# A routed expert kernel's prologue: K-major token ranks, a shorter slot list, and expert 0 transposed in two separate parts

## The diff under test

- Routing: ids are laid out on the host so that token k*128 + p sits in partition p, column k. The ranks come from two matmuls into one PSUM tile (-1 for later partitions times the one-hot, all ones times the running count), in place of one matmul, an add of its result and a multiply. `base_val` and `k_val` are replaced by one `token_val`, made by GpSimd; 16 list matmuls stand where there were 32. The slot comparisons are three VectorE instructions of four columns each and four columns on ScalarE; GpSimd makes none. Types are fp16 for bf16 and, in `running`, for fp32.
- Expert 0: x is transposed alone, VectorE subtracts x from xprev in row form, and the difference is transposed.
- The first product loops over k outside and f inside, and waits for each half of xk. For expert 0 the transposes of expert 1 stand between the halves.
- The receptance of experts 0 and 1 is two fp32 matmuls of xr in place of six of its high and low parts, without the rounding of xr.
- Twelve pair buffers in place of eight (still eight gathers ahead); the gather of e+8 goes ahead of the residual of e.
- All four copies of x to the output are issued after weight 4; before, one was at the start on ScalarE's queue.
- Warm-up: 6 matmuls of 256 columns after the ranks and 8 of 512 after the list, where there were 10 of 512 in a loop.

```diff
-        POOL_SLOTS, ACT_SLOTS = (4, 8, 13), (5, 10, 15)
-        WARM_ROUNDS, WARM = 2, 5
+        DVE_SLOTS, ACT_SLOTS = (slice(0, 4), slice(4, 8), slice(8, 12)), (12, 13, 14, 15)
+        EARLY_WARM, WARM = 6, 8
...
                 if e == 3:
                     sp.wait_ge(pair_in[1], 16)
+                if e == 4:
+                    sp.wait_ge(pair_in[2], 16)
+                if e == 5:
+                    fill(sp, range(B))
...
+            pool.wait_ge(onehot_ke_done, 1)
+            pool.tensor_tensor(token_val[:, :, :], onehot_ke[:, :, :], n_plus1[:, :, :],
+                               ALU.mult).then_inc(token_val_done, 1)
...
-            nc.vector.tensor_scalar(base_val[:, :, :].rearrange("p k e -> p e k"), onehot[:, :, :],
-                                    p_times_k[:, 0:1], None, ALU.mult).then_inc(slots_ready, 1)
-
-            dve.wait_ge(base_done, 1)
-            link(nc.vector.tensor_tensor(ranked[:, :, :], running[:, :, :],
-                                         ps_base.rearrange("p (e a) -> p e a", a=1).broadcast_to([P, E, K]), ALU.add))
+            nc.vector.tensor_tensor(onehot_ke[:, :, :], *to_ke(etab, tok_low), ALU.is_equal).then_inc(onehot_ke_done, 1)
+
+            dve.wait_ge(onehot_ke_done, 1)
+            dve.wait_ge(ranks_done, 1)
+            link(nc.vector.tensor_tensor(ranked_own[:, :, :], onehot_ke[:, :, :], ps_rank, ALU.mult))
             linked()
...
-            nc.vector.tensor_tensor(k_val[:, :, :].rearrange("p k e -> p e k"), onehot[:, :, :],
-                                    k_plus1[:, :, :], ALU.mult).then_inc(slots_ready, 1)
-            for k in range(K):
-                if k not in POOL_SLOTS + ACT_SLOTS:
-                    nc.vector.tensor_scalar(in_slot[:, k, :], slot_no[:, :], rank[:, k:k + 1], None,
-                                            ALU.is_equal).then_inc(slots_ready, 1)
+            for ks in DVE_SLOTS:
+                n = ks.stop - ks.start
+                nc.vector.tensor_tensor(in_slot[:, ks, :],
+                                        slot_no[:, :].rearrange("p (a c) -> p a c", a=1).broadcast_to([P, n, C]),
+                                        rank[:, ks].rearrange("p (k a) -> p k a", a=1).broadcast_to([P, n, C]),
+                                        ALU.is_equal).then_inc(slots_ready, 1)
...
+            dve.wait_ge(pair_in[0], 16)
+            nc.vector.tensor_tensor(dx0[:, :], pair[0][:, 0:D], pair[0][:, D:2 * D], ALU.subtract).then_inc(dx0_done, 1)
             dve.wait_ge(const_in, 16)
+            dve.wait_ge(xT_done, 1)
+            dve.wait_ge(tr_done, 1)
+            lerp(0, xkT[0], maa_k, xk_done)
+            lerp(0, xrT[0], maa_r, xr_done)
             dve.wait_ge(w_rT_hi_done, 1)
             nc.vector.tensor_tensor(w_rT_lo[:, :], w_rT, w_rT_hi[:, :].bitcast(F32),
                                     ALU.subtract).then_inc(w_rT_lo_done, 1)
+            difference(1)
+            dve.wait_ge(dx_done, 1)
+            lerp(1, xkT[1], maa_k, xk_done)
             rest_w2(0)
-            lerps(0)
-            lerps(1)
-            rest_xr(0)
+            lerp(1, xrT[1], maa_r, xr_done)
+            rest_h(0)
             rest_w2(1)
-            rest_h(0)
-            rest_xr(1)
...
+            def first_half(e, k):
+                w1 = wt[e % WS][:, 0:W2].rearrange("p (k f) -> p k f", k=DK)
+                if k == 0:
+                    pe.wait_ge(w_in[e % WS], 16 * (e // WS + 1))
+                    if e >= 2:
+                        pe.wait_ge(hT_lo_done, e - 1)
+                pe.wait_ge(xk_done, DK * e + k + 1)
+                for f in range(FK):
+                    ins = nc.tensor.matmul(ps_h[e % 2][:, f * C:(f + 1) * C], w1[:, k, f * P:(f + 1) * P],
+                                           xkT[e % 2][:, k * C:(k + 1) * C], start=(k == f == 0),
+                                           stop=(k == DK - 1 and f == FK - 1))
+                if k == DK - 1:
+                    ins.then_inc(h_done, 1)
...
+                if e < R32:
+                    pe.wait_ge(const_in, 16)
+                    pe.wait_ge(xr_done, e + 1)
+                    for k in range(DK):
+                        ins = nc.tensor.matmul(ps_r[e % 2][:, 0:D], xrT[e % 2][:, k * C:(k + 1) * C],
+                                               w_rT[:, k * D:(k + 1) * D], start=(k == 0), stop=(k == DK - 1))
+                    ins.then_inc(r_done, 1)
+                    return
...
-            with pe.Fori(0, WARM_ROUNDS):
-                keep_warm(WARM)
-            transpose(0)
-            keep_warm(2)
+            keep_warm(WARM)
+            transpose_first()
+            keep_warm(1)
+            first_half(0, 0)
             transpose(1)
-            first_product(0)
-            pe.wait_ge(w_rT_lo_done, 1)
+            first_half(0, 1)
             receptance(0)
             first_product(1)
```

More of the change, by code:

```diff
@@ L25 @@
 F32R = mybir.dt.float32r
-BF16 = mybir.dt.bfloat16
+F16 = mybir.dt.float16
 I32 = mybir.dt.int32
@@ L30 @@
 WS = 8
-PS = 8
+PS = 12
+AHEAD = 8
 OS = 4
+R32 = 2
 def build(nc, x, pairs, ids, consts, weights, out):
@@ L61, in build @@
         tok_low = sb("tok_low", [P, K], I32)
[L62 to L68, removed]
+        etab3 = sb("etab3", [P, E], I32)
+        etab = sb("etab", [P, E], I32)
+        not_first = sb("not_first", [P, E, K], F16)
+        n_plus1 = sb("n_plus1", [P, K, E], F16)
+        slot_no = sb("slot_no", [P, C], F16)
+        all_ones = sb("all_ones", [P, P], F16)
+        minus_later = sb("minus_later", [P, P], F16)
         ident = sb("ident", [P, P])
[L70 to L73, removed]
+        onehot_ek = sb("onehot_ek", [P, E, K], F16)
+        onehot_ke = sb("onehot_ke", [P, K, E], F16)
+        running = sb("running", [P, E, K], F16)
+        ranked_own = sb("ranked_own", [P, K, E])
         rank = sb("rank", [P, K])
[L75 to L78, removed]
+        slot_dist = sb("slot_dist", [P, 4, C])
+        in_slot = sb("in_slot", [P, K, C], F16)
+        token_val = sb("token_val", [P, K, E], F16)
         empty_far = sb("empty_far", [P, E])
@@ L87, in build @@
         orow = [sb(f"orow{s}", [P, D]) for s in range(OS)]
+        dx0 = sb("dx0", [P, D])
+        xrT = [sb(f"xrT{s}", [P, DK * C]) for s in range(R32)]
         xT = [sb(f"xT{s}", [P, DK * C]) for s in range(2)]
@@ L102, in build @@
         prevT, hT = [t[:, DK * C:2 * DK * C] for t in ps_tr], ps_h
-        ps_base = ps_r[0][:, 0:E]
+        ps_x0 = ps_y[0][:, 0:DK * C]
+        ps_rank = ps_r[0][:, 0:K * E].rearrange("p (k e) -> p k e", e=E)
         ps_list = ps_r[1][:, 0:E]
@@ L115, in build @@
         route = sem("route")
-        base_done = sem("base_done")
+        onehot_ke_done = sem("onehot_ke_done")
+        token_val_done = sem("token_val_done")
+        ranks_done = sem("ranks_done")
         slots_ready = sem("slots_ready")
-        pool_slots_ready = sem("pool_slots_ready")
         act_slots_ready = sem("act_slots_ready")
@@ L127, in build @@
         dx_done = sem("dx_done")
+        dx0_done = sem("dx0_done")
+        x0_done = sem("x0_done")
         tr_done = sem("tr_done")
@@ L163, in _ @@
         def _(sp):
-            sp.dma_start(tok[:, :], ids.rearrange("(p k) -> p k", k=K)).then_inc(tok_in, 16)
+            sp.dma_start(tok[:, :], ids).then_inc(tok_in, 16)
             for e in range(E):
@@ L171, in _ @@
                 sp.dma_start(wt[e % WS][:, :], weights[e]).then_inc(w_in[e % WS], 16)
-                if e == 4:
-                    fill(sp, range(1, B))
         @block.gpsimd
         def _(pool):
-            pool.iota(etab3[:, :, :], [[pow(HASH_PRIME, -1, E), E], [0, K]], channel_multiplier=0).then_inc(tables, 1)
+            pool.iota(etab3[:, :], [[pow(HASH_PRIME, -1, E), E]], channel_multiplier=0).then_inc(tables, 1)
             pool.memset(not_first[:, :, :], 1.0).then_inc(tables, 1)
-            pool.memset(earlier[:, :], 1.0).then_inc(tables, 1)
-            pool.wait_ge(tables, 3)
+            pool.memset(all_ones[:, :], 1.0).then_inc(tables, 1)
+            pool.memset(minus_later[:, :], -1.0).then_inc(tables, 1)
+            pool.wait_ge(tables, 4)
             pool.memset(not_first[:, :, 0:1], 0.0).then_inc(tables, 1)
-            pool.affine_select(out=earlier[:, :], in_=earlier[:, :], compare_op=ALU.is_gt, fill=0.0, base=0,
-                               pattern=[[1, P]], channel_multiplier=-1).then_inc(tables, 1)
-            pool.iota(p_times_k[:, :], [[0, 1]], channel_multiplier=K,
+            pool.affine_select(out=minus_later[:, :], in_=minus_later[:, :], compare_op=ALU.is_gt, fill=0.0, base=0,
+                               pattern=[[-1, P]], channel_multiplier=1).then_inc(tables, 1)
+            pool.iota(slot_no[:, :], [[1, C]], base=1, channel_multiplier=0,
                       allow_small_or_imprecise_dtypes=True).then_inc(tables, 1)
-            pool.iota(k_plus1[:, :, :], [[0, E], [1, K]], base=1, channel_multiplier=0,
```

(120 more changed lines are left out.)

9 lines of the change are left out of this document (2 added, 7 removed).

## The computation

```python
xprev = jnp.concatenate([shift_state[:, None, :], x[:, :-1]], axis=1)
dxprev = xprev - x
xk = x + dxprev * time_maa_k
xr = x + dxprev * time_maa_r
e_idx = token_ids.reshape(N) * HASH_PRIME % E
onehot = (e_idx[:, None] == jnp.arange(E)[None, :]).astype(jnp.int32)
pos = jnp.take_along_axis(jnp.cumsum(onehot, axis=0), e_idx[:, None], axis=1)[:, 0] - 1
keep = pos < C
slot = jnp.where(keep, e_idx * C + pos, E * C)
buf = jnp.zeros((E * C + 1, D)).at[slot].set(xk.reshape(N, D))
expert_in = buf[:E * C].reshape(E, C, D)
h = jnp.square(jax.nn.relu(jnp.einsum('ecd,edf->ecf', expert_in, w_key)))
expert_out = jnp.einsum('ecf,efd->ecd', h, w_value)
y = out_pad[slot].reshape(B, T, D)      # out_pad: expert_out and a row of zeros
r = jax.nn.sigmoid(jnp.einsum('btd,ed->bte', xr, w_recept))
return x + r * y
```

## The kernel as it stood

| what | before |
|---|---|
| median of 3 runs | 95.95 us (95.59 to 95.98) |
| the profiled execution's own time | 95.92 us |
| its span in the trace | 93.8 us |
| TensorE matmul busy | 78.3 us (83% of the span) |
| VectorE busy | 74.8 us (80%) |
| ScalarE busy | 61.7 us (66%) |
| GpSimd busy | 57.4 us (61%) |

### Profiler output for the unedited kernel

One profiled execution on the slowest core, in us unless ns is written; L12 is line 12 of the kernel. 1 busy time (PEld: TensorE's weight loads), 2 busy tenths in 40 slices (PEclk: granted clock), 3 DMA queues, 4 the chain that ended last, 5 costly groups with the idle time before them and its releaser, 6 DMA issues.

```text
span 93.8 us, 1877 instructions
## 1 busy us (share of the span) xinstructions
PE 78.3 (83%) x654; PEld 73.7 (79%) x654; DVE 74.8 (80%) x169; ACT 61.7 (66%) x121; POOL 57.4 (61%) x64
## 2 busy tenths in 40 slices
PE   0025998799999999999999999999999999999000
PEld 0024425799999999999999999999999999998000
DVE  2699812986999999999999999999999999974300
ACT  2609601388797877969697979797887979694000
POOL 6309677781000488888797978888888707165500
PEclk9999999999999999999999999999999999999965
DMA  1999947799998999999999999995311110101110
GB/s 28 389 398 426 419 133 196 218 405 417 482 416 358 386 426 414 421 414 423 412 419 419 419 410 409 418 416 217 114 59 50 56 50 7 51 12 38 56 56 0
DMA packets 4777, 25.46 MB, mean 271 GB/s; under 512 B 1012, under 2 KB 1014, under 8 KB 2656
## 3 DMA queue, kind: packets, MB, share of 16 engines
q1 hardware_dynamic: 2544, 18.36, 47.5%
q0 software_dynamic: 2048, 6.20, 18.6%
q10 hardware_dynamic: 176, 0.79, 2.3%
HBM read 23.34 MB, written 4.19 MB: 293 GB/s over the span
## 4 chain that ended last, share of the span: by engine, by line
PE 77%; DVE 8%; DMA 7%; issue 1%; POOL 1%; ACT 0%; DVEq 0%
PE ps_h L482 31%; PE ps_y L506 25%; PE ps_r L493 13%; PE ps_tr L471 7%; DMA pair<-pairs,gather_idx 4%; DMA tok<-ids 2%; DVE k_val L357 1%; PE ps_r L458 1%; POOL out L220 1%; DVE base_val L344 1%; DVE running L338 1%; DVE xkT L380 1%; DVE rank L353 1%; PE ps_r L460 0%; DVE ps_tr L374 0%
## 5 line engine op out<-in xcount | busy, mean ns | idle before, releaser
L482 PE MATMUL ps_h<-xkT,wt 128*128 128x128 f32 x256 | 31.3, 275 | 0.5 <-DVE xkT L380 0.5
L482 PEld LDWEIGHTS ps_h<-xkT,wt 128*128 128x128 f32 x256 | 30.0, 192 | 0.7 <-issue 0.7
L212 POOL TENSOR_TENSOR orow<-pair,gated 128x256 f32<-128x256 f32 x15 | 19.1, 1276 | 16.6 <-DMA out<-x 10.0
L398 DVE TENSOR_TENSOR w_lo<-wt,w_hi 128x1024 fp32r<-128x1024 f32 x16 | 20.0, 1251 | 2.0
L204 POOL DMA_INDIRECT pair<-pairs,gather_idx x16 | 17.1, 1067 | 5.5 <-issue 4.6
L220 POOL DMA_INDIRECT out<-orow,scatter_idx x16 | 16.2, 1010 | 5.1 <-POOL orow L212 4.2
L255 ACT ACTIVATE w_hi<-wt 128x1024 fp32r<-128x1024 f32 x16 | 16.8, 1049 | 0.3 <-DMA wt<-weights 0.3
L275 ACT ACTIVATE xrT_hi<-ps_tr 128x256 fp32r<-128x256 f32 x16 | 6.1, 384 | 10.0 <-DVE ps_tr L380 10.0
L506 PE MATMUL ps_y<-w_hi,hT_hi 128*128 128x256 f32 x64 | 11.5, 303 | 0.0
L259 ACT ACTIVATE relu<-ps_h 128x512 f32<-128x512 f32 x16 | 9.6, 598 | 3.0 <-PE ps_h L482 1.5
L393 DVE TENSOR_TENSOR hT_lo<-ps_h,hT_hi 128x512 fp32r<-128x512 f32 x16 | 11.0, 685 | 0.4 <-ACT hT_hi L269 0.4
(11 more groups left out here) (55 smaller groups left out, 103.0 us busy)
## 6 DMA issues: line engine op xcount, KB each, us to landing
wt<-weights SPq DMA_DIRECT2D x16, 1024.0 KB, 17.3
out<-x SPq DMA_DIRECT2D x3, 512.0 KB, 11.8
out<-x ACTq DMA_DIRECT2D x1, 512.0 KB, 6.7
cst<-consts ACTq DMA_DIRECT2D x1, 258.0 KB, 2.8
pair<-pairs,gather_idx POOLq DMA_INDIRECT x16, 7.3
out<-orow,scatter_idx POOLq DMA_INDIRECT x16, 3.1
tok<-ids SPq DMA_DIRECT2D x1, 8.0 KB, 2.3
```

Of the source, the lines that this page charges most:

```text
L212: pool.tensor_tensor(orow[e % OS][:, :], pair[e % PS][:, D:2 * D], gated[e % OS][:, :], ALU.add).then_inc(added, 1)
L398: nc.vector.tensor_tensor(w2_lo[e % 2][:, :], wt[e % WS][:, W2:2 * W2], w2_hi[e % 2][:, :].bitcast(F32), ALU.subtract).then_inc(w2_lo_done, 1)
L482: ins = nc.tensor.matmul(ps_h[e % 2][:, f * C:(f + 1) * C], w1[:, k, f * P:(f + 1) * P], xkT[e % 2][:, k * C:(k + 1) * C], start=(k == 0), ...
```

## Forecast, written ahead of the run

TensorE's gapless loop from expert 2's first product was taken to set the end, after a serial prologue: 1.2 us and 1.1 us gained, 0.5 given back, 1.8 us earlier; 94.1 us predicted, range 93.1 to 95.3.

## Timing with the edit

Change in run time: -1.3%.

The changed kernel has a median of 95.35 us over 20 executions (93.96 to 96.83), the kernel before 95.63 us over 20 (95.25 to 96.41). The ratio to the kernel before is 0.9868, with a 95% interval of 0.9839 to 0.9897, where the ten executions of the changed kernel that are over 1.5% above its fastest are left out; times the median of before that is 94.37 us (0.9868 x 95.63). Leaving them out flatters the kernel: the profiled one among them lost its time in the kernel's own first product, as shown next. With all 20 in, the medians differ by 0.3% only (95.35 / 95.63 = 0.997). Either way the gain is under 2%.

A forecast was written before the change was run, and what follows sets the result against it.

The forecast's parts named there:

- the right mechanism for the gain: Prologue: a shorter serial chain from ids to first products starts expert 2's first product near 22.6 us, 1.8 us earlier.
- the step that carries the gain to the end: TensorE from expert 2's first product: gapless 4.38 us periods until the tail, so the end moves as much as that product.
- The list of gather indices: Routing in the prologue: the gather index, at 9.89 us before, should come at about 8.7, 1.2 us gained.
- The gather of expert 0's rows: Prologue, between index and landing: the gather's duration was left unchanged at 4.04 us.
- From the landing to the first product: Expert 0's transposes and lerp: 2.55 us before, should take about 1.4 with the row-form difference, another 1.1 us gained.
- From there to expert 2's first product: Expert 0's first half to expert 2: 0.5 us given back, as expert 1's transposes now stand in the chain.
- The two fp32 receptances: Experts 0 and 1: each costs about 0.17 us more than six fp32r matmuls, though the wait for xr's low part goes.
- the tail and the residuals on GpSimd have room: After the prologue: the tail and GpSimd's residuals were said to have room; no size given.
- The other side: TensorE's clock: first products at half speed would lose about 2 us, giving about 96.3 us; slower was given 0.05.
- the idle microsecond before the gathered rows land: Before expert 0's transposes: the new warm-up ends about a microsecond before the rows land, the setting given for half-speed first products.
- the twelve pair buffers: Pair buffers for the gathers: said to bring nothing.

## Looking back

### Why the prediction came out right, and which of its steps missed

The forecast was 94.1 us with a range of 93.1 to 95.3; the ratio of the shorter half of the executions gives 94.37 us, the median of all 20 is 95.35, just outside that range. The forecast named the right mechanism for the gain, and two errors partly cancelled: the prologue gained more than was forecast, and the step that carries the gain to the end failed. That the number lies so close is in part luck. A faster kernel was given a chance of 0.87; it is faster, but by less than the 1.8 us that was forecast.

**Main cause of the gain.** The serial work before TensorE's unbroken loop got shorter. With TensorE at full speed, expert 2's first product starts 2.13 us earlier (22.10 us for 24.23 in the timelines); 1.8 us was forecast. Term by term:

- The list of gather indices was forecast 1.2 us earlier and came 1.14 us earlier (8.75 us for 9.89).
- The gather of expert 0's rows was left at 4.04 us and took 3.48: 0.56 us that the sum lacked (3.47 to 3.83 in the other profiles in which its chain was read). In the changed kernel no copy of x runs beside the first weights; that this is the reason was not tried alone.
- From the landing to the first product, 1.4 us was forecast; it is 1.55 us at full clock (12.87 to 14.42) and 1.80 at half (12.74 to 14.54), against 2.55 before.
- From there to expert 2's first product 0.5 us was to be given back, and at full clock 0.45 was (7.68 us for 7.23). The two fp32 receptances were each priced at 0.17 us more than the six fp32r matmuls; 0.87 us for 0.72 is 0.15.

**The step that failed: the end moves by as much as that first product moves.** It was said that the tail and the residuals on GpSimd have room. With the clock at full speed, the lead of 2.13 us shrank to 0.77 us by the last scatter, in three places: 0.38 us at a weight, 0.30 where VectorE and GpSimd meet, 0.50 in the tail (and 0.17 us on a wait of the last second product).

- *A weight.* Four copies of x now stand ahead of weight 5 where three did, and TensorE arrives two microseconds earlier. The weight was issued at 19.3 us in both kernels and landed 16.2 us later for 15.0, at 35.5 us, where TensorE now arrived at 35.2 (37.3 before). That took the 0.38 us. With ten warm-up matmuls after the list, expert 5's first product waited 0.56 us for the weight, with none between the ranks and the list 0.76 us; with GpSimd's old order alone only 0.12 us of lead went there. With weight 5 ahead of the copies and GpSimd's old order, the lead at expert 6 was the same as at expert 2 (2.30 and 2.29 us), in an execution at full speed; but GpSimd's first residual, which waits for the copies, then began at 35.3 us for 32.6, its gathers behind that came late, and 0.45 us was lost before expert 10 instead.
- *VectorE against GpSimd.* The subtraction for the second weight's low part takes 1.23 us on VectorE. Where GpSimd's residual has begun just before it, it takes 1.67 to 1.77 us, and two such in a row use up VectorE's slack: the first product behind them is 0.3 us late. With GpSimd's old order put back alone there were still two such (1.67 and 1.75 us); with weight 5 ahead of the copies as well, at full speed, none took over 1.28 us from 23 us on. So what decides is when the two engines meet. In the changed kernel, the row of VectorE first, then those of GpSimd:

```profile
69.53 1.76 DVE L414 TENSOR_TENSOR w_lo<-wt,w_hi 128x1024 fp32r<-128x1024 f32 x1
```

```profile
69.44 0.75 POOL L218 TENSOR_TENSOR orow<-pair,gated 128x256 f32<-128x256 f32 x1
70.47 1.69 POOL L226 DMA_INDIRECT out<-orow,scatter_idx  x1 [0.28 <-POOL orow L218]
```

  In the kernel before, the subtraction started first and GpSimd paid, which costs nothing there:

```profile
65.29 1.23 DVE L398 TENSOR_TENSOR w_lo<-wt,w_hi 128x1024 fp32r<-128x1024 f32 x1
65.38 1.74 POOL L212 TENSOR_TENSOR orow<-pair,gated 128x256 f32<-128x256 f32 x1
```

  The Trainium skill, "SBUF — State Buffer", section "SBUF: two separate sides", says that VectorE with two SBUF inputs and GpSimd reading SBUF share a port pair which whoever starts first holds for the whole instruction. The rows agree: the later starter is the one that grows.
- *The tail.* GpSimd waits for the gated rows ahead of the last scatter, which then comes 0.78 us after the last residual for 0.28 before. With GpSimd's old order put back alone it is 0.28 again. What takes the 0.5 us inside GpSimd is not shown.

**The other side was named rightly and given too little weight.** The prediction's way to a slower kernel was TensorE at half speed in the first products, about 2 us lost and 96.3 us in all. (94.1 and 2 us are 96.1.) That happens in a share of the executions: of six profiles with the changed kernel's warm-up three show it. In the one of 96.0 us the first half took 2.04 us for 1.13, and expert 2's first product came at 23.77 us for 22.10, 1.67 us lost, of which 1.21 were left at the last scatter. A kernel with weight 5 ahead of the copies and GpSimd's old order was profiled at both speeds: 93.80 us with the half at 1.13 us, 95.00 us with it at 2.05. Its last four executions were 93.8 us twice and 94.9 us twice; with TensorE kept busy from 3.2 to 11.7 us all four lay between 93.04 and 93.86 us. That speaks for the clock as what parts them, but most of these executions left no trace, and it is not all of the spread: with no warm-up matmuls ten executions lay between 94.17 and 95.94 us, with the half at 2.05 us in the profile of 94.85. The reason given for it in the prediction, the idle microsecond before the gathered rows land, was wrong: that time was 0.6 us, two more warm-up matmuls cut it to 0.25 and left the spread at 93.91 to 96.23 us, and TensorE stayed at full speed over an idle 1.46 us once it had reached it during the warm-up (ten matmuls in 3.06 us where eight took 3.57).

The Trainium skill, "TensorE: Matmul & The Clock Gate", section "What's actually happening", says that the number of matmuls at half speed differs from one run of the same kernel to the next. The traces agree: the same program has the first half at 1.13 us and at 2.04. The page puts the penalty under 1% of a typical span; here it is 1.67 of 94 us, 1.8%, at expert 2's first product, and 1.21 us, 1.3%, at the last scatter, and the measurement decides.

Open: how large the share of half-speed executions is, since most left no trace; why six of the changed kernel's first 20 took only 93.96 to 94.32 us, where its profile at full speed took 94.85; and what weight 5 ahead of the copies does alone (median 96.07 us, four executions), as its profile was at half speed. The parts of the prologue were not tried one by one: what each gained is read from the traces. No step of the prediction spoke of the twelve pair buffers except to say that they bring nothing; no run tried them.

### What to carry to other kernels

A shorter prologue pays at the end only if every transfer and every other engine keeps up with the earlier start: look for weights that landed just in time, for helpers that share a port with the second busiest engine, and for the last wait of the tail. Where TensorE's first real work comes soon after the start, take several executions and compare their spread, not one median, and look in more than one trace: here the same program ran its first product at either clock. Keeping TensorE busy from 3.2 us to the end of the warm-up took the ratio from 0.9861 to 0.9734, with four executions each and intervals that overlap a little.

### What the runs showed of the hardware that was not expected

- With no matmul added between the ranks and the list, and eight after it, TensorE can still be at full speed at 12.86 us; with both it can be at half speed until after 16 us. With TensorE busy nearly without a gap from 3.2 to 11.7 us, the four executions lay within 0.82 us (93.04 to 93.86).
- A residual of 128x256 on GpSimd that starts 0.1 us before a 128x1024 subtraction on VectorE lengthens the latter from 1.23 to 1.76 us; the other way round GpSimd's grows from 0.74 to 1.74 us.
- With GpSimd's wait for the gated rows moved ahead of the last scatter, the scatter came 0.78 us after the last residual instead of 0.28, in each of the five profiles with that order (0.78 or 0.79 us).
